# Turning the normalized rows by way of DRAM and VectorE instead of TensorE in an attention and feed-forward kernel

**Profiler page.** How to read it: one execution, slowest core, us unless ns; L and a number is a source line. 1 busy time by engine, 2 the same in 40 slices (tenths; PEclk the granted TensorE clock), 3 DMA queues, 4 the chain that set the end, 5 groups by cost and what they waited for, 6 DMA issues and landing times.

```text
span 1868.8 us, 43439 instructions; the slowest of 8 cores (1859.0 to 1868.8 us)
## 1 busy us (share of the span) xinstructions
PE 1748.4 (94%) x14636; PEld 1031.6 (55%) x14636; DVE 1378.8 (74%) x2322; ACT 1111.2 (59%) x1589; POOL 583.2 (31%) x317
## 2 busy tenths in 40 slices
PE   2699999999999996699999999999999999999998
PEld 2468777767876773344444444444444444444444
DVE  5477789986777986667767777777777687677774
ACT  2556665666666664665665656656656656656553
POOL 3245555555555553121121121121211211211210
PEclk9899999999999997899999999999999999999999
DMA  9678656666765665101111111111111111111000
GB/s 296 185 237 235 171 166 175 158 165 170 183 175 149 175 166 182 62 35 46 58 35 46 57 35 51 52 46 47 44 46 58 35 46 57 35 46 57 35 35 23
DMA packets 93736, 190.34 MB, mean 102 GB/s; under 512 B 40912, under 2 KB 40944, under 8 KB 93392
## 3 DMA queue, kind: packets, MB, share of 16 engines
q1 hardware_dynamic: 92976, 187.23, 34.3%
q0 software_dynamic: 544, 0.35, 0.2%
HBM read 143.38 MB, written 35.65 MB: 96 GB/s over the span
## 4 chain that ended last, share of the span: by engine, by line
PE 69%; DVE 11%; issue 8%; ACT 5%; SPq 3%; DMA 2%; DVEq 1%; ACTq 0%
PE PY L739 18%; PE PH L713 16%; PE PA L513 6%; PE PA L523 5%; PE PYW L778 5%; PE PC L513 4%; PE PB L523 4%; PE PYW L530 4%; DVE HG L1052 3%; SPq L321 3%; DVE HMX L1059 2%; ACT HQI L1384 1%; DMA W2Q<-Wg 1%; DVE HQB L1067 1%; PE PC L543 1%
## 5 line engine op out<-in xcount | busy, mean ns | idle before, releaser
L713 PE MATMUL PH<-W1Q,XNT 128*128 128x512 fp8e4 x2048 | 468.0, 382 | 10.8 <-DVE XNT L820 10.8
L739 PE MATMUL PY<-W2Q,HQF 128*128 128x512 fp8e4 x2048 | 463.0, 379 | 0.0
L713 PEld LDWEIGHTS PH<-W1Q,XNT 128*128 128x128 bf16 x2048 | 197.6, 98 | 234.8 <-issue 18.6
L739 PEld LDWEIGHTS PY<-W2Q,HQF 128*128 128x128 bf16 x2048 | 196.5, 98 | 219.8 <-issue 0.5
L494 POOL TENSOR_TENSOR ATN<-ATBB,RR 128x1024 bf16<-128x1024 bf16 x32 | 60.8, 1901 | 634.7 <-DVE RR L1120 634.7
L1052 DVE SCALAR_TENSOR_TENSOR HG<-PH,A1ALL,B1BC 128x1024 f32<-128x1024 f32 x128 | 163.0, 1273 | 11.2 <-PE PH L713 11.2
L1369 ACT ACT_TABLE_LOAD x32 | 41.1, 1283 | 218.4 <-DVE HG L1052 218.4
L1384 ACT ACTIVATE HQI<-HG,QS 128x1024 int8<-128x1024 f32 x128 | 136.6, 1137 | 46.3 <-DVE QS L1129 46.3
L506 POOL TENSOR_TENSOR XB<-X,B2BC 128x1024 f32<-128x1024 f32 x32 | 84.4, 2636 | 248.9 <-DVE YOUT L1147 248.9
L1369 ACT ACTIVATE HG<-HG 128x1024 f32<-128x1024 f32 x128 | 134.8, 1053 | 35.7 <-DVE HG L1052 35.3
L1059 DVE TENSOR_REDUCE HMX<-HG 128x1 f32<-128x1024 f32 x128 | 154.8, 1209 | 0.3 <-issue 0.3
(11 more groups left out here) (191 smaller groups left out, 2902.9 us busy)
## 6 DMA issues: line engine op xcount, KB each, us to landing
X<-x SPq DMA_DIRECT2D x64, 512.0 KB, 4.9
WST<-w1t SPq DMA_DIRECT2D x64, 512.0 KB, 5.0
WST<-w2t SPq DMA_DIRECT2D x64, 512.0 KB, 4.2
y<-YOUT SPq DMA_DIRECT2D x32, 512.0 KB, 2.6
scr_g<-GO SPq DMA_DIRECT2D x32, 256.0 KB, 3.2
QZ<-QT SPq DMA_DIRECT2D x64, 128.0 KB, 5.8
scr_att<-GO SPq DMA_DIRECT2D x32, 256.0 KB, 4.5
GBB<-scr_g SPq DMA_DIRECT2D x32, 256.0 KB, 2.6
```

The lines of the kernel that those rows point to most:

```text
L713: m = e.matmul(PH[pr % 2][:, ns * 512:(ns + 1) * 512], XNT[c % 2][:, kt, :], W1Q[:, lo:lo + 512], start=(kt == 0), stop=(kt == 7))
L739: m = e.matmul(PY[:, ns * 512:(ns + 1) * 512], HQF[:, kt, :], W2Q[:, kt * E + ns * 512: kt * E + (ns + 1) * 512], start=(kt == 0), stop=(k ...
```

**Timings so far.**

| what | value |
|---|---|
| time, median of 3 runs | 1870.09 us (1869.6 to 1870.33) |
| profiled execution: its own time | 1870.39 us |
| its span on the slowest core | 1868.8 us |
| busy: PE, DVE, ACT, POOL | 94%, 74%, 59%, 31% |
| 400 to 500 us: PE, DVE, ACT, POOL busy | 98.07, 73.59, 65.84, 55.72 us |
| 300 to 400 us (weights are cut to three values): PE, DVE busy | 95.54, 90.51 us |
| DMA share, 400 to 500 us | 0.67 |
| WK matmuls of two chunks begin at | 426.71 and 446.35 us, 19.64 us apart |
| 256 KB stores from GO, median to landing, 400 to 466 us | 3.3 us (gates), 4.5 us (attention outputs) |

**Task.**

```python
xn = layernorm(x)                       # no affine part, eps 1e-5
# attention branch: 16 heads of 64
q, k = l2norm(xn @ Wq), l2norm(xn @ Wk) # per head
v    = xn @ Wv
dt   = softplus(xn @ Wa + dt_bias)
cum  = cumsum(log(exp(-exp(A_log) * dt) + 1e-8))
out  = ((q @ k.T) * tril(exp(cum_i - cum_j))) @ v
att  = (rmsnorm_per_head(out) * rms_w * silu(xn @ Wg)) @ Wo
# feed-forward branch: BitLinear (8-bit rows, ternary weights), 1024 -> 4096 -> 1024
ffn  = bitlinear(gelu(bitlinear(xn, w1, b1)), w2, b2)
y    = x + att + ffn
```

**Modification.** In the attention stage, for chunks 1 to 31, VectorE still writes XN; SyncE stores it to a scratch tensor in DRAM, waits for the store to land, and loads it back in four pieces into the buffer of x (XS is that buffer seen as bf16): partition 32 q + t holds, for each block g of 32 tokens, the 256 channels q * 256 to q * 256 + 255 of token 32 g + t. One VectorE `transpose`, which turns each block of 32x32 by itself, then writes XNT (`squares`). It comes after the copy of LT; the copy `rows` that it replaces came earlier, ahead of `decayed(a, 0)`. Which channel lies where in XNT is another than before, and the host permutes the rows of Wq, Wk, Wv, Wg and Wa to match; chunk 0 is written in the permuted order and still turned by TensorE. The next load of x into the buffer waits for the transpose and not for XN. Some semaphores are merged, and waits counted anew.

```diff
--- before.py
+++ after.py
...
     sAtt = nc.dram_tensor("scr_att", [T, E], BF16).ap()
     sG = nc.dram_tensor("scr_g", [T, E], BF16).ap()
     sWo = nc.dram_tensor("scr_wo", [E, E], BF16).ap()
+    sXN = nc.dram_tensor("scr_xn", [T, E], BF16).ap()
 
     es = contextlib.ExitStack()
     esA = contextlib.ExitStack()
...
         consts.append((SELB[64 + 16 * t:80 + 16 * t, :], dIdb[0:16, 0:16]))
     NCONST = 16 * len(consts)
     NINIT = 18
+
+    XS = [t[:].bitcast(BF16)[:, 0:E] for t in X]
     heads = lambda t, n: t[:].rearrange("p (h d) -> p h d", h=n)
     QT3 = [heads(t, 8) for t in QT]
     VB3 = [heads(t, 16) for t in VB]
...
     def sp(e):
         def load_x(c):
             if c >= 2:
-                e.wait_ge(s_xn, c - 1)
+                e.wait_ge(s_xnt, c - 1)
             r = c % NCH * C
             e.dma_start(out=X[c % 2][:], in_=dx[r:r + C, :]).then_inc(d_x[c % 2], 16)
 
...
                 e.dma_start(out=QZ[64:128, :, 128:256], in_=QT3[a % 2][64:128, :, :]).then_inc(d_qz, 16)
             if 1 <= c <= NCH:
                 load_w(4 * c - 2)
+            if c + 1 < NCH:
+                e.wait_ge(s_xn, c + 2)
+                e.dma_start(out=sXN[(c + 1) * C:(c + 2) * C, :], in_=XN[:]).then_inc(d_xnw, 16)
             if 1 <= c <= NCH:
                 load_w(4 * c - 1)
+            if c + 1 < NCH:
+                e.wait_ge(d_xnw, 16 * (c + 1))
+                for q in range(4):
+                    e.dma_start(out=XS[(c + 1) % 2][32 * q:32 * q + 32, :].rearrange("t (g w) -> t g w", g=4),
+                                in_=sXN[(c + 1) * C:(c + 2) * C, q * 256:(q + 1) * 256].rearrange(
+                                    "(g t) w -> t g w", g=4)).then_inc(d_xnr, 16)
             if c == NCH + 1:
                 e.wait_ge(s_g, NCH)
                 e.dma_start(out=B1BC[:], in_=dB1.broadcast_to([128, FF])).then_inc(d_bias, 16)
...
                 elif c:
                     e.wait_ge(s_vb, c)
                 plain(PB, WV, c, s_v, (s_kz, a + 1) if a >= 0 else None)
-            if c + 1 < NCH:
-                e.wait_ge(s_xn, c + 2)
-                if a >= 0:
-                    e.wait_ge(s_e, 2 * a + 1)
-                else:
-                    e.wait_ge(s_kt, 1)
-                turn(PAT, XN, 8, s_tx)
             if 0 <= a < NCH:
                 if o >= 0:
                     e.wait_ge(s_m, o + 1)
...
                     e.wait_ge(s_kt, 1)
                 else:
                     e.wait_ge(s_e, 2 * a + 1)
-                plain(PA, WG, c, s_g, (s_xnt, c + 2) if c + 1 < NCH else None)
+                plain(PA, WG, c, s_g)
                 e.wait_ge(s_stg, c + 1)
                 e.wait_ge(s_cc, c + 1)
                 e.wait_ge(s_kn, c + 1)
...
 
         def front2(c):
             e.wait_ge(s_rs, c + 1)
-            if c:
-                e.wait_ge(s_tx, c)
-            e.tensor_scalar(out=XN[:], in0=X[c % 2][:], scalar1=MV[:, 2 * c:2 * c + 1],
+            if c == 1:
+                e.wait_ge(s_tx, 1)
+            elif c:
+                e.wait_ge(d_xnw, 16 * (c - 1))
+            xn, xc = XN[:], X[c % 2][:]
+            if c == 0:
+                xn = xn.rearrange("p (k a i) -> p a k i", k=8, a=4)
+                xc = xc.rearrange("p (a k i) -> p a k i", k=8, a=4)
+            e.tensor_scalar(out=xn, in0=xc, scalar1=MV[:, 2 * c:2 * c + 1],
                             scalar2=RSA[:, c:c + 1], op0=OP.subtract, op1=OP.mult).then_inc(s_xn, 1)
 
 
+        def squares(c):
+            e.wait_ge(d_xnr, 64 * c)
+            if c >= 2:
+                e.wait_ge(s_g, c - 1)
+            e.transpose(out=XNT[c % 2][:].rearrange("p k (g j) -> p g k j", g=4),
+                        in_=XS[c % 2].rearrange("p (g k i) -> p g k i", g=4, k=8)).then_inc(s_xnt, 1)
+
+
         def rows(j):
-            e.wait_ge(s_tx, j + 1)
+            e.wait_ge(s_tx, j - NCH + 2 if j else 1)
             if 2 <= j <= NCH + 1:
                 e.wait_ge(s_g, j - 1)
             elif j > NCH + 1:
...
             if c == 0:
                 project(2)
                 project(3)
-            if c + 1 < NCH:
-                rows(c + 1)
             if 0 <= a < NCH:
                 decayed(a, 0)
             weights(c, 2)
...
                     e.wait_ge(s_pe, 2 * (c - 1))
                     e.wait_ge(s_rd, c - 1)
                 e.tensor_copy(out=LT[c % 2][:].rearrange("p b t -> p (b t)"), in_=PTT).then_inc(s_lt, 1)
+            if c + 1 < NCH:
+                squares(c + 1)
             if 0 <= a < NCH:
                 decayed(a, 1)
             if 0 <= a < NCH:
...
     bf16c = lambda a: np.ascontiguousarray(
         np.asarray(a, dtype=np.float32).astype(ml_dtypes.bfloat16))
 
+
+
+    order = lambda w, k, f: w.reshape(4, k, 32, f, -1).transpose(1, 3, 0, 2, 4).reshape(w.shape)
+
     jj, ii = np.meshgrid(np.arange(128), np.arange(128), indexing="ij")
     tri = (jj <= ii).astype(np.float32)
     maskneg = np.where(jj <= ii, 0.0, NEG).astype(np.float32)
...
     onespar[64:128, 1] = 1.0
 
     base = {
-        "Wq": f32(L0_attn_Wq), "Wk": f32(L0_attn_Wk), "Wv": f32(L0_attn_Wv),
-        "Wg": f32(L0_attn_Wg), "Wo": f32(L0_attn_Wo), "Wa": f32(L0_attn_Wa),
+        "Wq": f32(order(np.asarray(L0_attn_Wq), 8, 1)), "Wk": f32(order(np.asarray(L0_attn_Wk), 8, 1)), "Wv": f32(order(np.asarray(L0_attn_Wv), 8, 1)),
+        "Wg": f32(order(np.asarray(L0_attn_Wg), 8, 1)), "Wo": f32(L0_attn_Wo), "Wa": f32(order(np.asarray(L0_attn_Wa), 8, 1)),
         "A_log": f32(L0_attn_A_log).reshape(1, H),
         "dt_bias": f32(L0_attn_dt_bias).reshape(1, H),
         "rms_w": f32(L0_attn_rms_w).reshape(D, 1),
...
```

More of the change, by code:

```diff
@@ L192, in build_program @@
     d_stg = [sem("d_stg%d" % i) for i in range(16)]
-    d_wa, d_swo, d_wo = sem("d_wa"), sem("d_swo"), sem("d_wo")
+    d_wa, d_wo = sem("d_wa"), sem("d_wo")
     d_x, d_wst = sem2("d_x"), sem2("d_wst")
     d_qz, d_sg, d_satt = sem("d_qz"), sem("d_sg"), sem("d_satt")
+    d_xnw, d_xnr = sem("d_xnw"), sem("d_xnr")
     s_tx, s_xnt = sem("s_tx"), sem("s_xnt")
@@ L210, in build_program @@
     s_var, s_lnv, s_rs, s_xn = sem("s_var"), sem("s_lnv"), sem("s_rs"), sem("s_xn")
-    s_m2, s_l2, s_r2, s_rra = sem("s_m2"), sem("s_l2"), sem("s_r2"), sem("s_rra")
+    s_m2, s_lr, s_rra = sem("s_m2"), sem("s_lr"), sem("s_rra")
     s_k, s_kt, s_ksq, s_q, s_qt, s_qsq = (sem("s_k"), sem("s_kt"), sem("s_ksq"),
@@ L368, in sp @@
                     e.dma_start(out=sWo[n * 128:(n + 1) * 128, :],
-                                in_=WOB[:, n * E:(n + 1) * E]).then_inc(d_swo, 16)
+                                in_=WOB[:, n * E:(n + 1) * E]).then_inc(d_wo, 16)
         def load_xb(c):
@@ L389, in sp @@
         e.wait_ge(d_sg, 16 * NCH)
-        e.wait_ge(d_swo, 16 * 8)
+        e.wait_ge(d_wo, 16 * 8)
         load_b(0)
@@ L769, in pe @@
                 if b == 0:
-                    e.wait_ge(d_wo, 16 * 8)
+                    e.wait_ge(d_wo, 16 * 16)
                 e.wait_ge(s_atgf, b + 1)
@@ L886, in turned @@
             e.wait_ge(s_xq, c + 1)
-            e.wait_ge(s_tx, NCH + c)
+            if c:
+                e.wait_ge(s_tx, c + 1)
+            else:
+                e.wait_ge(d_xnw, 16 * (NCH - 1))
             e.tensor_copy(out=XN[:], in_=XQI[:]).then_inc(s_xqb, 1)
@@ L964, in dve @@
             if c == NCH:
-                e.wait_ge(s_r2, 1)
+                e.wait_ge(s_lr, 2)
                 e.tensor_mul(RRA[:], RRA[:], RSA[:]).then_inc(s_rra, 1)
@@ L1300, in act @@
                 e.wait_ge(s_m2, 1)
-                e.activation(out=RRA[:], in_=RRA[:], func=AF.Ln, bias=C1E6[:]).then_inc(s_l2, 1)
-                e.wait_ge(s_l2, 1)
-                e.activation(out=RRA[:], in_=RRA[:], func=AF.Exp, scale=-0.5).then_inc(s_r2, 1)
+                e.activation(out=RRA[:], in_=RRA[:], func=AF.Ln, bias=C1E6[:]).then_inc(s_lr, 1)
+                e.wait_ge(s_lr, 1)
+                e.activation(out=RRA[:], in_=RRA[:], func=AF.Exp, scale=-0.5).then_inc(s_lr, 1)
             if c in (9, 25):
```

**Outcome.** New time over old: 1.0205, so slower.

| | before | changed |
|---|---|---|
| time, median | 1870.21 us (1869.6 to 1871.55) | 1909.34 us (1905.91 to 1910.18) |
| ratio | | 1.0205, 95% interval 1.0187 to 1.0222 |
| span of the profiled execution, slowest core | 1868.8 us | 1907.0 us |
| mean granted clock of that core | 0.981 | 0.972 |
| WK of the last chunk (31) begins | 693.05 us | 730.41 us |

The change costs 39 us. Of the 38.2 us between the two spans 37.4 have come by the start of the last chunk's WK, so the loss lies in the attention stage.

What follows compares the result with a forecast made beforehand. TensorE was taken to bound the attention stage; won transposes, waiting and the way through DRAM summed to about +0.35 us a chunk, +11 us over 31 chunks, giving 1881 us, range 1861 to 1902.

Steps and rivals of the forecast that it cites:

- The work taken away: Attention stage, TensorE: eight transposes a chunk removed, 0.44 us; over 31 chunks TensorE could win 14 us.
- The transpose: VectorE, behind LT: one transpose of 128x1024 bf16, taken as 1.15 us, between 0.69 and 1.22 us.
- the quiet chunks: Head of a chunk near 430 us: TensorE waits about 0.5 us for VectorE's transpose, eating the 0.44 us won.
- the chunks that cut weights: Attention chunks where VectorE is fuller still: an expected loss of 0.1 to 0.3 us there.
- The way through DRAM: XN's store and loads: loads land near 445, about when the transpose could start; late attention store delays GO, 0 to 1 us a chunk.

**Why the prediction named the right direction but about a quarter of the loss.**

**The main cause.** The time went from 1870.21 to 1909.34 us because VectorE's transpose stands behind the copy LT (a small tile that VectorE hands to TensorE just ahead of the next chunk), so that TensorE's first matmuls of a chunk (WK, the projection to K) wait for it. That wait costs more than the transposes taken from TensorE, and in the chunks that cut feed-forward weights to three values it also brings TensorE's clock down. With that one call moved ahead of the cutting of weights and of LT, and all else as in the changed kernel, the kernel took 1882.34 us: by the medians 27 of the 39 us are in the place of one VectorE operation (the ratio to the kernel before falls from 1.0205 to 1.0047).

**The work taken away was sized right.** It was said that TensorE would save 0.44 us a chunk by the eight transposes. With the transpose early, a quiet chunk takes 19.20 instead of 19.64 us.

**The transpose was sized right, and the quiet chunks nearly so.** VectorE's transpose was taken as 1.15 us; it takes 1.16 us from start to next start (1.24 alone). The Trainium skill, "Vector Engine (DVE) Microarchitecture Reference", section "3.8 The reshape front-end and per-opcode configuration", says that it sustains one element per cycle in each lane; no run here shows a rate per cycle, only that the transpose of 1024 values a lane takes about as long as VectorE's multiply of as many fp32 values out of PSUM (1.21 us). It was said that TensorE would wait about 0.5 us for it; it pauses 0.73 us, and a quiet chunk (one that only loads and sums weights) grows by 0.36 us. Twelve of them make 4.3 of the 5.4 us that the quiet chunks lose; the rest is one slow WK at their edge (1.6 us, at 430.53 us) and one-off delays in both kernels.

**The step that failed: the chunks that cut weights.** There 0.1 to 0.3 us a chunk were forecast, for the reason alone that VectorE is fuller there. Measured: 25.9 us over 14 chunks, 1.85 us each. Two things were left out.

- The engines wait for each other in a ring: LT and the transpose on VectorE, WK on TensorE, its copy KT on ScalarE, the squares SQ of it and the rest of the chunk on VectorE, up to the next LT. In the kernel before, a round was 0.65 us from LT to WK (342.62 to 343.27), 5.18 on to SQ (348.45) and 14.97 on to the next LT (363.42), 20.80 us. In the changed kernel, at full clock, it is 1.68 us (407.14 to 408.82), 5.17 (413.99) and 14.83 (428.82), 21.68 us. So WK comes 1.03 us later each time round, and only 0.14 comes back: the copy that is gone saves 0.61 us, but other work on VectorE takes longer, above all the two cuts of weights ahead of LT, which mostly begin 3.64 us before it (425.18 to 428.82) where it was mostly 2.91 to 3.18. They now begin at another point of GpSimd's work (beside a select and then a multiply), which may be why, but that was not tested. From WK to WK most chunks take 21.69 us at full clock instead of 20.80, which over 14 chunks is 12.5 us.
- Behind 11 of the 14 the clock falls. TensorE pauses 1.33 us for LT, does 0.35 us of work, pauses 0.92 to 0.95 us for XNT, and then WK takes 5.36 instead of 3.73 us, at a mean granted clock of 0.67. Nine of the slow WKs lie within the 14 distances: 9 x 1.63 = 14.7 us; the others begin the quiet chunk 17 and the last chunk, 31. The kernel before pauses 0.88 us there (at 343.04 us) and, on the core compared, has no slow WK from chunk 1 on. That the pauses do it was shown by filling them: with 18 idle matmuls in each chunk that cuts weights, nothing taken away, every WK behind these chunks takes 3.73 us on the slowest core, ten of the 14 chunks take 21.69 us, and the time is 1893.98 us.

The first chunk of each of the two groups is held up by other waits, 3.2 us together, and a few of these chunks were already held up in the kernel before: its 14 take 295.5 us, 4.3 more than 14 x 20.80. 12.5 + 14.7 + 3.2 - 4.3 = 26.1 us, against the 25.9 measured.

**The way through DRAM was given a part that it does not have.** XN is stored to DRAM and loaded back in four pieces. It was said that the loads would land just when the transpose could start and that the attention store, held back in the queue, would delay GO by 0 to 1 us a chunk. In the quiet chunk at 430 to 452 us the loads are issued by 445.05 us and take 3.0 us (median), so they are there by about 448, and the transpose starts at 450.68, behind LT. The store lands in 2.8 us (median), near 448 as well, and GO is filled at 450.19 when PA is done. Without the store and the loads the kernel still took 1908.32 us; the kernel before with this store and these loads added (nobody read what was loaded) took 1878.81 us against 1873.48, which is 5.3 us. Where the way through DRAM does cost is chunks 2 to 5, where other weights are still being moved: 83.0 us grew to 90.5, and to 89.8 with the store and loads alone. There GO waits for the attention store, as the forecast had it for all chunks:

```profile
116.99 1.01 ACT L1381 CAST GO<-PA 128x1024 bf16<-128x1024 f32 x1 [2.07 <-DMA scr_att<-GO]
```

**The sum.** Forecast: 31 x 0.35 = 11 us, without a split of the 0.35. Measured, from the starts of WK: 25.9 (cutting weights) + 7.5 (early) + 5.4 (quiet) - 1.5 (ahead of chunk 1) = 37.3 us of the 38.2 by which the spans differ. The range ended at 1902 us. It had no term for the clock: with the pauses filled by idle matmuls the kernel took 1893.98 us, which lies within it. The direction came out as forecast, for a reason that holds only in part: the wait for the transpose was foreseen, its cost in the chunks that cut weights was not.

**What stays open.** Why 3 of the 14 WKs keep full clock behind the same two pauses (those at 340.50 and 408.82 us are two of them) isn't settled; each comes after two or three slow ones. Nor does the length of a single pause settle it: behind one of 2.80 us (118.15 us in the changed kernel) WK kept full clock, behind ones of 2.63 and 2.78 us with the transpose early it did not. With the transpose early the time is still 0.47% above the kernel before; the early chunks lose 6.8 us there and the ones that cut weights 10.3, against 2.5 won in the quiet ones. VectorE waits for the loads in 17 of its transposes then (33.8 us in all, 28.8 of them ahead of chunk 10), and in the early chunks TensorE waits behind it, 4.08 us at 119.72 us; whether an earlier place in the queue would end that was not tried.

**What to carry to other kernels.**

Work moved from a full engine to one with idle time is only free where its result isn't what the full engine waits for next: look at which operation stands last before the bounding engine's next start, and put the moved work ahead of it, into the idle time itself. In a stage where two engines wait for each other in a ring, count the new operation once around the ring, from trigger to trigger, and not by busy time. A pause of TensorE costs more than its length if the clock falls behind it, so when a change lets two pauses come close together, price the matmuls behind them at both levels of the clock.

**What the runs showed of the hardware that was not expected.**

- Two pauses of 1.33 and 0.95 us with 0.35 us of TensorE work in a stretch of 2.63 us were followed by 64 matmuls that took 5.36 instead of 3.73 us at a mean clock of 0.67, though TensorE had worked at full clock without a break in the 5.9 us before. With VectorE's transpose ahead of LT, single pauses of 1.49 to 1.84 us before WK left it at 3.73 us, and two of 2.63 and 2.78 us did not.
- Idle matmuls in those pauses, 18 of them in each chunk that cuts weights, made the changed kernel 15 us faster (1909.34 to 1893.98 us).
- 512 KB more DMA traffic a chunk (a 256 KB store and four 64 KB loads) left the quiet chunks and those that cut weights as they were on the slowest core: 236.2 and 295.4 us with it, 237.2 and 295.5 without (over all cores 236.2 to 238.9 and 294.8 to 299.4, against 235.7 to 237.5 and 293.7 to 295.7).
